# One-core decoder layer: shared expert four blocks at a time with stationary weights, bf16 parts for its second product, pair weights by exponentials, ranks by group sums

## What was changed

The shared expert is cut into 12 units: four groups of four blocks, times three slices (128, 128 and 96) of the 352 hidden features. Its weights become the stationary operand and 512 token columns move, so the hidden values come out already transposed. They are split into three bf16 parts by ScalarE copies and VectorE subtractions, and the second product is nine bf16 matmuls a block instead of three float32 ones; its two PSUM results alternate. The last unit's element work goes in halves. The pair weights come from an exponential on ScalarE for the first 12 blocks, and from powers on GpSimd only for the last four. Ranks and counts use one bf16 sum for each of the first four groups of blocks, and the small rank matmuls are placed later on TensorE. The input transposes of the first four blocks are issued during the convolution stage, and the routed tiles get transposed buffers that are free after unit 8.

```diff
+BG = 4
+SU = len(SP_) * B // BG
+SLOTS_H = 5
...
 # SyncE
+            def load_parts(b):
+                g = b // BG
                 sp.wait_ge(parts_ready, b + 1)
+                if g >= 2:
+                    sp.wait_ge(sa_done, 3 * (g - 1))
+                sp.dma_start_transpose(xq[g % 2][:, b % BG, :, :], parts[:, one(b), 0:PARTS]...).then_inc(shp_in[g % 2], 16)
...
+                if h >= HEADS - BG - 1 and h < HEADS - 1:
+                    load_parts(h - (HEADS - BG - 1))
...
-                    sp.wait_ge(sa_done, B - RING + t + 1)
+                    sp.wait_ge(sa_done, SU - 3)
...
 # TensorE
+            def shared_up(u, lo=0, hi=12):
+                g, k = u // 3, u % 3
+                first, n = SP_[k]
+                if lo == 0:
+                    pe.wait_ge(shp_in[g % 2], 16 * BG * (g // 2 + 1))
...
+                    else:
+                        pe.wait_ge(sh_ready, u - 1)
+                steps_up = [(q, c, m) for q in range(3) for c in range(C) for m in range(2)]
+                for q, c, m in steps_up[lo:hi]:
+                    last = pe.matmul(p_pair[u % 2][m][0:n, :], sw13s[:, c, m * SI + first:m * SI + first + n],
+                                     xq[g % 2][:, :, q * C + c, :], start=(q == 0 and c == 0), stop=(q == 2 and c == C - 1))
...
             def rank_of(g):
...
+                last = pe.matmul(p_rank[:, lo * TOP:hi * TOP, :], cstb[:, B_STRI:B_STRI + P], hot[:, lo * TOP:hi * TOP, :],
+                                 start=(g == 0), stop=False)
+                if hi < HEADS:
+                    pe.matmul(p_rank[:, hi * TOP:NB, :], cstb[:, B_ONES:B_ONES + P],
+                              hsum[:, g:g + 1, :].to_broadcast([P, NB - hi * TOP, E]), start=False, stop=False)
+                for n in range(lo * TOP, hi * TOP - 1):
...
             turn_x2(HEADS - 4, 0)
             score(HEADS - 5, 1)
-            rank_of(0)
             turn_back(HEADS - 1, 1)
             turn_x2(HEADS - 3, 1)
             score(HEADS - 4, 0)
-            pe.wait_ge(ffn_in, 16 * 2)
-            shared_up(0, 0, 0)
-            rank_of(1)
+            rank_of(0)
             turn_x2(HEADS - 2, 0)
             score(HEADS - 3, 1)
-            shared_up(0, 0, 1)
+            rank_of(1)
+            turn_x2(HEADS - 1, 1)
+            score(HEADS - 2, 0)
             rank_of(2)
-            score(HEADS - 2, 0)
-            count_of(0, HOT_SETS[2][1])
-            turn_x2(HEADS - 1, 1)
+            for g in range(3):
+                count_of(g)
             score(HEADS - 1, 1)
+            pe.wait_ge(ffn_in, 16 * 2)
+            shared_up(0, 0, 4)
             rank_of(3)
-            count_of(*HOT_SETS[3])
+            count_of(3)
+            shared_up(0, 4, 6)
             rank_of(4)
-            count_of(*HOT_SETS[4]).then_inc(rank_done, 1)
+            count_of(4).then_inc(rank_done, 1)
+            shared_up(0, 6, 12)
+            def shared_down(g):
+                for b in range(g * BG, (g + 1) * BG):
+                    if b >= 2:
+                        pe.wait_ge(z0_ready, b - 1)
+                    for k, (lo, n) in enumerate(SP_):
+                        u = 3 * g + k
+                        pe.wait_ge(sparts_ready, u + 1 if u < SU - 1 else SU + b % BG // 2)
+                        for q in range(3):
+                            last = pe.matmul(p_z[b % 2], shp[u % SLOTS_H][0:n, q, b % BG * S:(b % BG + 1) * S], sw2s[0:n, k, :],
+                                             start=(k == 0 and q == 0), stop=(k == 2 and q == 2))
+                    last.then_inc(z_done, 1)
...
+            for u in range(1, SU):
+                shared_up(u)
+                if u >= 4 and u % 3 == 1:
+                    shared_down(u // 3 - 1)
+            shared_down(B // BG - 1)
...
 # VectorE: mult(u) = silu * second half; share_rest(u) = that minus its high part; share_low(u) = rest minus middle part
+            def shared(u):
...
+                share_rest(u, whole)
+                if u >= 4 and u % 3 == 1:
+                    share_low(u, whole)
+                    g = u // 3 - 1
+                    for b in range(g * BG, (g + 1) * BG):
+                        shared_z(b)
+                if u + 1 == SU - 1:
+                    for i in range(2):
+                        mult(u + 1, halves[i], i)
+                else:
+                    mult(u + 1, whole)
+                if not (u >= 4 and u % 3 == 1):
+                    share_low(u, whole)
...
 # ScalarE: shared_silu(u), share_high(u) and share_mid(u) are one instruction each
+            a.activation(sg[:, 0:TAIL - 2, :], best8[:, 0:TAIL - 2, 0:TOP], ACT.Exp, scale=-1.0).then_inc(weight, 1)
...
+                share_high(u, whole)
+                if u >= 4 and u % 3 == 1:
+                    share_mid(u, whole)
...
+                    shared_silu(u + 1, whole)
+                if not (u >= 4 and u % 3 == 1):
+                    share_mid(u, whole)
...
 # GpSimd
+            def share_of(r, m):
+                then(g.tensor_scalar(sg[:, r, :], sg[:, r, :], 8.0e37, 1.0, ALU.min, ALU.add))
+                then(g.tensor_tensor(sgsum[:, r], sg[:, r, 0], sg[:, r, 1], ALU.add))
+                then(g.tensor_tensor(sgsum[:, r], sgsum[:, r], half[:, 2:3].to_broadcast([P, m]), ALU.pow))
+                g.tensor_tensor(wts[:, r, :], sg[:, r, :], ..., ALU.mult).then_inc(wts_ready, 1)
+            g.wait_ge(weight, 1)
+            share_of(slice(0, TAIL - 2), TAIL - 2)
             g.wait_ge(best_ready, HEADS)
-            g.tensor_tensor(sg[:, :, :], ..., best8[:, :, 0:TOP], ALU.pow).then_inc(weight, 1)
-            ...
-            g.tensor_tensor(sg[:, :, :], sg[:, :, :], minus_one, ALU.pow).then_inc(weight, 1)
-            ...
+            tail_b = slice(TAIL - 2, HEADS)
+            then(g.tensor_tensor(sg[:, tail_b, :], ..., best8[:, tail_b, 0:TOP], ALU.pow))
+            share_of(tail_b, 4)
```

More of the change, by code:

```diff
@@ L162, in decoder_layer @@
         parts = w13room[:, W13:W13 + B * ROW32].bitcast(BF16).rearrange("p (b d) -> p b d", b=B)
-        xp = [sb(f"xp{k}", [P, 3 * C, S], BF16) for k in range(RING)]
+        xq0 = sb("xq0", [P, RING, 3 * C, S], BF16)
+        xp = [xq0[:, k, :, :] for k in range(RING)]
+        XQ = RING * 3 * C * S // 2
+        xq = [xq0[:, :, :, :], roomy[:, E * 2 * D - 2 * D - XQ:E * 2 * D - 2 * D].bitcast(BF16).rearrange(
+            "p (o k s) -> p o k s", o=RING, k=3 * C)]
         shift1 = [sb(f"shift1{j}", [P, 1]) for j in range(2)]
@@ L207, in decoder_layer @@
         ys = [late(D) for k in range(RING)]
+        SHP = 3 * BG * S // 2
+        shp4 = sb("shp4", [P, SHP])
+        shp = [part.bitcast(BF16).rearrange("p (q s) -> p q s", q=3) for part in
+               (*(shared_room[:, B * D + k * SHP:B * D + (k + 1) * SHP] for k in range(3)), late(SHP), shp4[:, :])]
         SLOTS = 2
@@ L237, in decoder_layer @@
         p_logit = [p_s[:, 0:E] if b >= HEADS - 3 and b % 2 else p_y[:, 0:E] for b in range(HEADS)]
+        p_pair = [(p_kv, p_qs[:, 0, :]), (p_y[:, :], p_x2[:, :])]
+        p_mult = [p_t[:, :, :].rearrange("p g s -> p (g s)"), p_kv]
+        p_left = [p_8, p_qs[:, 0, :]]
         p_x2n = p_t[:, 0:2, :].rearrange("p g s -> p (g s)")
@@ L349, in decoder_layer @@
         sh_ready = sem("sh_ready")
-        shT_done = sem("shT_done")
-        shT_ready = sem("shT_ready")
+        shigh_ready = sem("shigh_ready")
+        srest_ready = sem("srest_ready")
+        smid_ready = sem("smid_ready")
+        sparts_ready = sem("sparts_ready")
+        shp_in = [sem(f"shp_in{j}") for j in range(2)]
         z_done = sem("z_done")
@@ L473, in load_x1 @@
                              x1d[bass.ds(h * HEAD, HEAD), :, :]).then_inc(x1_back[j], 16)
-            def load_parts(b, k):
+            def load_parts(b):
+                g = b // BG
                 sp.wait_ge(parts_ready, b + 1)
[L477 to L480, removed]
+                if g >= 2:
+                    sp.wait_ge(sa_done, 3 * (g - 1))
+                sp.dma_start_transpose(xq[g % 2][:, b % BG, :, :], parts[:, one(b), 0:PARTS].rearrange("p o d -> p (o d)")
+                                       ).then_inc(shp_in[g % 2], 16)
             def second(h, j):
@@ L492, in _ @@
             load_x1(HEADS - 1, 1)
-            for b in range(RING):
-                load_parts(b, b)
             sp.wait_ge(prod_done, 2 * HEADS)
[L496 to L500, removed]
+            for b in range(BG, 2 * BG):
+                load_parts(b)
+            for k in range(W2_PARTS):
+                r = slice(k * E // W2_PARTS, (k + 1) * E // W2_PARTS)
+                sp.dma_start(w2s[:, r, :, :], w2[:, r, :, :]).then_inc(w2_in, 16)
+            for b in range(2 * BG, B):
+                load_parts(b)
             xs_v = xsd.rearrange("(t p) d -> t p d", p=P)
@@ L720, in score @@
                 last.then_inc(logit_done, 1)
[L722 to L729, removed]
+            def shared_up(u, lo=0, hi=12):
[3 more added lines that the diff above has]
```

(176 more changed lines are left out.)

32 lines of the change are left out of this document (8 added, 24 removed).

## The computation

```python
TOPK = 2                      # D = 256, E = 16 experts, I = 176, SI = 2 * I = 352
def _mlp(x, w1, w2, w3):
    h = silu(x @ w1.T) * (x @ w3.T)
    return h @ w2.T
scores = sigmoid(xf @ gate_w.T)                  # float32
topv, topi = top_k(scores, TOPK)
topv = topv / topv.sum(-1, keepdims=True)
dw = zeros((T, E)).at[arange(T)[:, None], topi].add(topv)
y0 = _mlp(xf, sw1, sw2, sw3)                     # the shared expert, every token
for e in range(E):                               # a scan over the experts
    y0 = y0 + _mlp(xf, w1[e], w3[e], w2[e]) * dw[:, e:e+1]
out = layernorm(xf + y0)
```

## Where the time went without the edit

| what | value |
|---|---|
| time, median of 3 | 411.34 us |
| profiled execution: its time / its span | 408.59 / 406.8 us |
| mean granted TensorE clock, share of full | 0.968 |
| busy share PE / DVE / ACT / POOL | 87% / 55% / 43% / 54% |
| chain that ended last: PE / POOL / DMA / issue | 60% / 16% / 10% / 6% |
| 216 to 232 us: PE busy, granted clock | 14.91 of 16 us, 0.79 |
| 232 to 252 us: PE busy, granted clock, DMA share | 20.00 of 20 us, 1.00, 0.94 |
| 273 to 281 us: PE busy, granted clock | 4.42 of 8 us, 0.84 |

### Profiler output for the unedited kernel

One profiled execution on the slowest core, in us unless ns is written; L12 is line 12 of the kernel. 1 busy time (PEld: TensorE's weight loads), 2 busy tenths in 40 slices (PEclk: granted clock), 3 DMA queues, 4 the chain that ended last, 5 costly groups with the idle time before them and its releaser, 6 DMA issues.

```text
span 406.8 us, 7050 instructions
## 1 busy us (share of the span) xinstructions
PE 353.2 (87%) x2129; PEld 259.5 (64%) x2129; DVE 222.0 (55%) x627; ACT 176.2 (43%) x497; POOL 219.4 (54%) x353
## 2 busy tenths in 40 slices
PE   1779889899958999999998999996999999997670
PEld 0265479799736878888886777763667667664220
DVE  6810359878717777887765342222455555553181
ACT  0213425666632344334462222221667776775043
POOL 3200187667646667766626977760344544554282
PEclk9999989999989999999996999998999999998997
DMA  8940049931134344443241489647988999872693
GB/s 246 366 123 2 0 170 363 366 136 40 34 100 103 110 118 127 122 119 97 79 87 37 112 245 247 211 156 85 176 157 179 177 169 157 199 143 79 200 330 105
DMA packets 88763, 61.76 MB, mean 152 GB/s; under 512 B 60328, under 2 KB 82136, under 8 KB 88728
## 3 DMA queue, kind: packets, MB, share of 16 engines
q1 hardware_dynamic: 80328, 35.34, 37.7%
q0 software_dynamic: 6736, 22.84, 18.2%
q10 hardware_dynamic: 1664, 3.15, 2.1%
HBM read 22.48 MB, written 26.24 MB: 120 GB/s over the span
## 4 chain that ended last, share of the span: by engine, by line
PE 60%; POOL 16%; DMA 10%; issue 6%; DVE 3%; SPq 2%; ACT 2%; ACTq 0%; POOLq 0%
PE p_t L840 8%; POOL xsd L1644 7%; PE p_o L697 7%; PE p_qs L818 6%; PE p_k L818 6%; PE p_k L679 3%; DMA x1d<-x1r 3%; PE p_k L681 3%; PE p_k L680 3%; PE p_qs L603 3%; DMA xall<-in_x_dram 3%; PE p_qs L828 2%; PE p_qs L634 2%; PE p_k L565 2%; PE p_o L619 2%
## 5 line engine op out<-in xcount | busy, mean ns | idle before, releaser
L1651 POOL DMA_INDIRECT ypd<-room,idw x47 | 45.1, 960 | 58.5 <-ACT room L1438 57.9
L840 PE MATMUL p_t<-roomy 88*128 x282 | 39.0, 274 | 1.5 <-ACT room L1438 1.5
L1644 POOL DMA_INDIRECT xsd<-w13room,pos x32 | 31.0, 968 | 9.7 <-issue 8.5
L1485 POOL TENSOR_TENSOR kbd<-shared_room,cst 128x512 f32<-128x512 f32 x16 | 16.7, 1049 | 30.2 <-ACT shared_room L1285 20.9
L1542 POOL TENSOR_TENSOR room<-ctxr 128x768 f32<-128x768 f32 x16 | 27.3, 1704 | 7.7 <-PE p_k L681 7.7
L840 PEld LDWEIGHTS p_t<-roomy 88*128 88x128 bf16 x282 | 26.7, 97 | 5.8 <-issue 2.2
L727 PE MATMUL p_qs<-sw13s,xp 128*128 128x352 bf16 x96 | 30.1, 324 | 0.0
L727 PE MATMUL p_k<-sw13s,xp 128*128 128x352 bf16 x96 | 30.1, 324 | 0.0
L818 PE MATMUL p_k<-w13room,xp 128*128 x144 | 26.3, 320 | 3.7 <-DMA xp<-xsd 3.3
L818 PE MATMUL p_qs<-w13room,xp 128*128 x138 | 25.4, 321 | 1.6 <-DMA xp<-xsd 0.9
L801 PE MATMUL p_o<-sw2s,shT 128*128 128x256 f32 (+1 forms) x96 | 24.3, 390 | 0.6 <-ACT shT L1414 0.6
(11 more groups left out here) (246 smaller groups left out, 906.2 us busy)
## 6 DMA issues: line engine op xcount, KB each, us to landing
xsd<-room POOLq DMA_DIRECT2D x3, 2352.0 KB, 15.7
w13room<-ypd SPq DMA_DIRECT2D x16, 256.0 KB, 5.9
ctxr<-in_ctx_dram SPq DMA_DIRECT2D x16, 192.0 KB, 3.1
w13room<-in_w_dram SPq DMA_DIRECT2D x16, 176.0 KB, 3.2
xsd<-room POOLq DMA_DIRECT2D x1, 2156.0 KB, 27.7
w13room<-in_xT_dram ACTq DMA_DIRECT2D x4, 512.0 KB, 5.6
xall<-in_x_dram SPq DMA_DIRECT2D x4, 512.0 KB, 9.4
toe<-kerd SPq DMA_DIRECT2D x16, 128.0 KB, 3.2
```

The lines of the kernel that those rows point to most:

```text
L840: last = pe.matmul(p_ye, hp[j][:, q, k, :], w2s[:, bass.ds(e, 1), k, :].rearrange("p o n -> p (o n)"), start=(q == 0 and k == 0), stop=(q ...
L1644: g.indirect_dma_start(xsd, bass.IndirectOffsetOnAxis(pos[:, n:n + 1], 0), parts32[:, b, :], None).then_inc(scattered[k], 16)
L1651: g.indirect_dma_start(ypd, bass.IndirectOffsetOnAxis(idw[:, t, 0:1].bitcast(U32), 0), ys[k][:, :], None).then_inc(ys_stored[k], 16)
```

## On the chip

Faster: a run takes 1.1% less time than it did.

The changed kernel took 406.82 us (median of 4 runs, 403.78 to 410.79) against 410.88 us: ratio 0.9887, 95% interval 0.9839 to 0.9935. In a later call, with 12 runs beside 22 of the kernel before, it was 407.88 against 410.77 us: 0.9923, 0.9881 to 0.9965. It gained 3 to 4 us, about 1%.

The account below looks back on a forecast made before the run. Two chains, GpSimd's scatters and TensorE's shared expert, bound the first routed tile. 8 plus 2 us saved against 11.7 lost, plus the 2.76 us wait and partly its slow matmuls gone: net about 2.5, so 408.8 us, range 402.5 to 413.5.

Parts of the forecast that it names:

- The scatters start some 10 us earlier and drop off the path: GpSimd's chain: with powers of 8 and 4 columns, about 3 us instead of 5.44, scatters start some 10 us earlier.
- Units and groups cost 2.6 and 3.9 us, and 8 us of matmuls are saved: TensorE's shared expert: 12 units and 4 groups need 47 us where 16 steps need 55, so 8 saved.
- The 2 us more for fewer rank matmuls: TensorE ahead of the last turn and scores: fewer rank matmuls give about 2 us more.
- TensorE stands 2.9 us three times and some 3 at the end, 11.7 in all: Shared expert: TensorE waits for VectorE's PSUM emptying in units 4, 7, 10 and for the last unit's parts; 11.7 us lost.
- Both chains must shrink: Up to the first routed tile at 278.24 us: GpSimd's and TensorE's chains end nearly together, so both must get shorter.
- The other side: each stand brings the half clock, 1.8 us three times: TensorE behind each new stand: half clock costs about 1.8 us more three times, time near 414 us; slower given 0.20.

## Looking back

### Why the prediction was right on the whole, and where it failed

The prediction was 408.8 us, faster, with a range of 402.5 to 413.5; the changed kernel took 406.82 and, in a second call, 407.88 us, against 410.9 and 410.8. Two chains run to the first routed tile, GpSimd's scatters and TensorE's shared expert, and the later one counts. The main cause of the gain: the first tile no longer waits 2.76 us for scattered rows. The new pair weights alone do that in the old kernel, which then took 403.55 us, a gain of 7.2. The main cause of its being only 3 to 4 us is the rewritten shared expert: TensorE stands 11.2 us in it, which makes TensorE's chain the later one and gives the difference back. With its second products issued one unit later, the same work took 398.71 us.

- *The scatters start some 10 us earlier and drop off the path.* Right: 219.91 instead of 232.21 us. With the old weights put back into the changed kernel the scatters started 10 us later again and the time was 408.09, hardly changed, so there they are off the path either way, and 2.7 us of the gain don't need the new weights.
- *Units and groups cost 2.6 and 3.9 us, and 8 us of matmuls are saved.* Right: 2.59 us a unit and 0.98 a block make 47 us, where 16 steps of 3.45 made 55. The 2 us more for fewer rank matmuls were put without a row, and no run has them alone; the last block's scores came 3.1 us sooner (212.56 instead of 215.63 us).
- *TensorE stands 2.9 us three times and some 3 at the end, 11.7 in all.* Right in the sum, by some luck in the parts: 4.18, 2.52, 2.52 and 2.00 us, 11.2 in all. The first was longer because VectorE, busy 12.44 of the 13.2 us from 217 to 230.2 us, also had the row positions and tile owners to make. Where the products came one unit later, the first three shrank to 1.60 us in sum.
- *Both chains must shrink.* This is the step that failed. The old TensorE chain ended at 275.5 us and then waited 2.76 us for rows; the scatters alone had to shrink to win that. The prediction had TensorE's chain 1.7 us longer (10 saved, 11.7 lost), so its gain of 2.5 was all from the wait's end and the slow matmuls behind it, some 4.2 us. Measured with the new weights alone that term is the largest: the time fell by 7.2 us. The two traces differ by 6.7 us: 2.76 are the wait, 2.7 a shorter tile stage, and 2.8 a block's step that ran at half clock in the kernel before (granted clock 1.00 against 0.79 from 216 to 232 us), less 2.0 as the stage was reached later. The weights aren't shown to have caused the clock's part.
- *The other side: each stand brings the half clock, 1.8 us three times.* Partly. The clock fell in the first stand, to 1.2 GHz for 6 us, and behind the last; behind the two of 2.52 us it stayed at 2.4 GHz. With the stands filled by idle matmuls the time was 404.44, 3.4 us less, so this happened in the changed kernel and cost about that much, and the kernel was still faster than before. The Trainium skill ("TensorE: Matmul & The Clock Gate", the section on HAM oscillation) says that waits between bursts of matmuls let the clock fall, so that each burst starts slow. The first stand agrees with that (nine matmuls in 2.10 instead of 1.16 us), the two of 2.52 us do not. With the old weights in the changed kernel one stand of 2.52 us did bring slow matmuls (three in 0.84 instead of 0.49 us).

That the sum came out near is luck, as its two errors were of opposite sign: the weights were worth 7.2 us instead of 4.2, and the rewritten stage lost more. From the same row ahead of the stage to the first routed tile the changed kernel took 75.18 us, and the old kernel with the new weights 69.31: TensorE's chain is 5.9 us longer, not 1.7. Half clock makes up that difference: 3.0 us behind the first stand (12.75 us instead of 9.75 for the same work) and 1.7 behind the last (5.1 instead of 3.5, where with products later and old weights the clock stayed up), while the stands came to 0.5 less.

Two things stay open. The pair of profiled executions differs by only 1.4 us, all of it in a quicker start of the routed tiles; the rest of the 3 to 4 us lies between executions that have no trace. And the ranks by group sums were never run alone; with products later and the old weights, where TensorE waits 10.35 us for rows and the scatters alone count, the time was 2.6 us below the kernel before, which is likely the earlier scores' worth.

### What to carry to other kernels

Where two chains meet at one point, run each part of a change alone: here one part was worth 7.2 us, both together 3 to 4, and a third order of the same work 12.1. When a consumer engine's order of work is fixed, place a producer's burst so late that the buffers it needs are emptied on the way; count the operations in a row ahead of the emptying one, as six of 0.6 to 0.7 us made the two stands of 2.52 us here. And an idle TensorE can cost more than its idle time, so look at the granted clock behind a stand, not only at the stand. Last, measure two traces from a row that both have ahead of the change: executions of the changed kernel came to it 1.6 us apart.

### What the runs showed of the hardware

- A power on GpSimd costs by the column: 5.44 us for 32, 1.68 for 8, 1.03 for 4.
- Matmuls of 256 columns whose result nobody uses made the kernel 3.4 us faster (404.44 against 407.88), because the granted clock stayed at 1.00 behind the first stand that they filled, where it had been 0.50 for 6 us.
- The clock fell in stands of 4.18, 3.87 and 3.86 us. Behind those of 2.52 us it stayed up in five of six cases, and in the sixth (the changed kernel with the old weights) it fell within 1 us of work. Behind a last stand of 1.91 to 2.00 us it fell within some 1.3 us of work in five traces and not in the sixth (products later and old weights). What sets these apart, the runs don't show.
- In the kernel before and in the same kernel with the new weights, TensorE did the same for some 14 us, row by row 2.00 us apart, and yet the granted clock from 216 to 232 us was 0.79 in one and 1.00 in the other.
